# Biases folded into weight rows, states centred by TensorE, new routing and a new tick table in a recurrence with top-2 experts

### What does this kernel compute?

```python
x = x + _layernorm(_L0_ffn_ref(...))                    # closed by this stage
x = x + _layernorm(_L1_attn_ref(_layernorm(x), ...))    # recurrence over 512 steps
x = x + _layernorm(_L1_ffn_ref(_layernorm(x), ...))     # experts
# recurrence, per step:
h_tilde = tanh(c_t + r_t * (u * s));  s = z_t * s + (1 - z_t) * h_tilde
# experts:
scores = softmax(xt @ Wg + bg);  topk_probs, topk_idx = top_k(scores, 2)
h  = gelu(einsum('nd,edh->enh', xt, W1) + b1)           # H = 512
eo = einsum('enh,ehd->end', h, W2) + b2
out = topk_probs[0] * eo[topk_idx[0]] + topk_probs[1] * eo[topk_idx[1]]
```

### What was edited?

- The experts' inner bias b1 and the gate's bias bg become the last row of W1 and Wg. A normed token sums to zero, so its last element is minus the sum of the others; the token's last element is set to 1, and each weight row has the old last row subtracted. TensorE does that once at the start (eight 128x512 matmuls and one small one), ScalarE copies the results, and they go to the packed weights in memory. With no bias per partition left, the gelu of a unit is one 128x512 activation and no longer four of 128x128.
- The states are turned by a matmul with a centring matrix, not by a plain transpose, so they arrive centred. The rows of x are centred early and their mean is added back later by GpSimd, so the sums and centrings of states and tokens on VectorE are gone.
- The top 2 are found by maximum, first index and exclusion, with 128x64 operations; before, all pairs were compared with 128x512 operations.
- The counts use a scan over the token tiles on VectorE and three matmuls; before, 8 + 1 + 7 matmuls.
- The long VectorE operations of the side work inside the loop are cut in two halves on neighbouring ticks, except in the last block's norms; GpSimd takes over one of the two z tables.
- All side work has new ticks; a unit starts every 4 ticks (before 5).

```diff
+        ROUTE = ("den", "recip", "probs", "best0", "eq0", "rank0", "chosen0", "mask0", "rest", "best1", "eq1", "rank1",
+                 "chosen1", "mask1", "sel", "cum")
+        PLACE = ("over", "tiles", "upto", "start", "place", "mslot", "slot_f", "slots", "passed", "owner_f", "owner")
+
+        def plan(last):
+            s = 1 if last else 2
+            at = {"turn": 0, "square0": 4, "var0": 7, "rs0": 7 + s, "scale0": 11 + s, "add": 11 + 2 * s,
+                  "square1": 11 + 3 * s, "var1": 14 + 3 * s, "rs1": 14 + 4 * s, "scale1": 18 + 4 * s}
+            if last:
+                at = {"turn": 0, "square0": 4, "var0": 6, "rs0": 7, "scale0": 10, "add": 11, "square1": 12, "var1": 14,
+                      "rs1": 15, "scale1": 18}
+            t = at["scale1"] + s
+            at |= {"tokens": t + 1, "copy0": t + 3, "copy1": t + 4, "logits": t + 5, "max": t + 8, "shift": t + 9,
+                   "exps": t + 10}
+            at |= {name: t + 14 + n for n, name in enumerate(ROUTE)}
+            t += 14 + len(ROUTE)
+            at |= {"count": t + 1}
+            at |= {name: t + 4 + n for n, name in enumerate(PLACE)}
+            t = at["slots"]
+            at |= {"scatter": t + 1, "fetch": t + (18 if last else 36)}
+            at |= {"units": max(at["fetch"] + 10, 0 if not last else 126)}
+            return at
+
+        SPU = 4
+        WHEN = [plan(i == NB - 1) for i in range(NB)]
+        for i in range(NB):
+            at = WHEN[i]
+            end = at["units"] + SPU * (SLOTS - 1)
+            at |= {"whole": at["scatter"] + 20, "gather": end + 16, "weigh": end + 46, "r_square": end + 62,
+                   "r_var": end + 64, "r_rs": end + 69, "r_scale": end + 74, "finish": end + 79, "store": end + 80}
+        TICKS = NB * P + WHEN[NB - 1]["store"] + 1
...
+        P_AT = [None, 2, 84, P + 84]
+        P_STEPS = {"y_total": (0, 18), "y_centre": (2, 20), "y_square": (4, 22), "x_total": (4, 24), "x_centre": (6, 26),
+                   "y_var": (8, 30), "y_rs": (10, 32), "y_scale": (13, 35), "x_add": (15, 37), "x_square": (17, 39),
+                   "x_var": (22, 42), "x_rs": (24, 44), "x_scale": (28, 47)}
...
+            sp.dma_start(last_m[:, :], c_last).then_inc(loaded, 16)
+            sp.dma_start(raw1[:, 0:E // 2, :], w1_in[0:E // 2].rearrange("e d h -> d e h")).then_inc(loaded1, 16)
+            sp.dma_start(raw1[:, E // 2:E, :], w1_in[E // 2:E].rearrange("e d h -> d e h")).then_inc(loaded1, 16)
...
+            sp.wait_ge(new1_sb, E)
+            sp.dma_start(pack_d[:, 0:P - 1, 0:H].rearrange("e p h -> p e h"), new1[0:P - 1, :, :]).then_inc(packed1, 16)
...
+            sp.dma_start(pack_d[:, P - 1, 0:H], b1_in).then_inc(packed, 16)
+            sp.dma_start(pack_d[:, :, 2 * H:ROW], b2_in.unsqueeze(1).to_broadcast([E, P, P])).then_inc(packed, 16)
+            sp.wait_ge(wg_sb, 1)
+            sp.dma_start(wg_t[P - 1:P, :], bg_in.unsqueeze(0)).then_inc(wg_all, 16)
...
+                half = z[:, n % 2, 0:P, 4 * h:4 * h + 4]
+                pool.wait_ge(z_sb, GB * n + h + 1)
+                pool.tensor_scalar(mul[:, n % 2, 1:P + 1, 4 * h:4 * h + 4, S_], half, -0.5, 0.5, ALU.mult, ALU.add)\
+                    .then_inc(zc_sb, 1)
+                pool.tensor_scalar(half, half, 0.5, 0.5, ALU.mult, ALU.add).then_inc(zh_sb, 1)
+
+            def whole_x(i):
+                Xi = X[:, 8 * i:8 * i + 8, :]
+                pool.wait_ge(normed, 2 * i + 2)
+                pool.wait_ge(x_whole, i)
+                pool.tensor_scalar(x_mean[:, :], x_total[:, i, :], 1.0 / P, None, ALU.mult).then_inc(x_meant, 1)
+                pool.wait_ge(x_meant, i + 1)
+                pool.tensor_tensor(Xi, Xi, x_mean[:, :].unsqueeze(2).to_broadcast([P, B, P]), ALU.add).then_inc(x_whole, 1)
...
                 for t in range(B):
-                    mm = pe.transpose(ps[:, T_N + t // 4, P * (t % 4):P * (t % 4) + P],
-                                      link[:, 1:P + 1, t:t + 1, S_:S_ + 1].rearrange("p t b s -> p (t b s)"),
-                                      ident[:, :])
+                    mm = pe.matmul(ps[:, T_N + t // 4, P * (t % 4):P * (t % 4) + P],
+                                   link[:, 1:P + 1, t:t + 1, S_:S_ + 1].rearrange("p t b s -> p (t b s)"),
+                                   centre_m[:, :], start=True, stop=True)
...
             def count(i):
-                pe.wait_ge(selected, i + 1)
+                pe.wait_ge(summed_up, i + 1)
                 at = T_N + 1
-                rows = sel[:, :, :].rearrange("p t e -> p (t e)")
-                for t in range(B):
-                    pe.matmul(ps[:, at, 0:E], ones[:, :], sel[:, t, :], start=(t == 0), stop=(t == B - 1))
-                pe.matmul(ps[:, at, B * E:2 * B * E], earlier[:, :], rows, start=True, stop=False)
-                for t in range(1, B):
-                    mm = pe.matmul(ps[:, at, B * E + E * t:2 * B * E], ones[:, :], rows[:, 0:B * E - E * t],
-                                   start=False, stop=(t == B - 1))
-                mm.then_inc(counted, 1)
-
+                pe.matmul(ps[:, at, 0:E], ones[:, :], cum[:, :, B - 1], start=True, stop=True)
+                pe.matmul(ps[:, at, B * E:2 * B * E], notyet[:, :], sel[:, :, :].rearrange("p e t -> p (e t)"),
+                          start=True, stop=False)
+                pe.matmul(ps[:, at, B * E:2 * B * E], ones[:, :], cum[:, :, :].rearrange("p e t -> p (e t)"),
+                          start=False, stop=True).then_inc(counted, 1)
+
+            for e in range(E):
+                pe.wait_ge(loaded1, 32)
+                pe.matmul(ps[:, e, :], last_m[:, :], raw1[:, e, :], start=True, stop=True).then_inc(new1_ps, 1)
+            pe.wait_ge(new1_sb, E)
+            pe.matmul(ps[:, 7, 0:E], last_m[:, :], wg[:, :], start=True, stop=True).then_inc(wg_ps, 1)
...
+            def state_square(i):
+                act.wait_ge(y_ps, i + 1)
+                act.wait_ge(summed, 2 * i)
+                act.activation(flat(square8[:, :, :]), ps[:, T_N:T_N + 2, :].rearrange("p a n -> p (a n)"), ACT.Square)\
+                    .then_inc(squared, 1)
+
+            def token_square(i):
+                act.wait_ge(added, i + 1)
+                act.activation(flat(square8[:, :, :]), flat(X[:, 8 * i:8 * i + 8, :]), ACT.Square).then_inc(squared, 1)
...
-            def gelu(j, k, c):
+            def gelu(j, k):
                 M = SLOTS * j + k
-                if c == 0:
-                    act.wait_ge(up_ps, M + 1)
-                    act.wait_ge(down_ps, max(0, M - 2))
-                op = act.activation(hid[:, M % 3, c, :], ps[:, T_U + M % 2, P * c:P * c + P], ACT.Gelu,
-                                    bias=ring[:, M % RING, 2 * H + c:2 * H + c + 1])
-                if c == HCH - 1:
-                    op.then_inc(hid_sb, 1)
+                act.wait_ge(up_ps, M + 1)
+                act.wait_ge(down_ps, max(0, M - 2))
+                act.activation(hid[:, M % 3, :, :].rearrange("p c n -> p (c n)"), ps[:, T_U + M % 2, :], ACT.Gelu)\
...
+            y_square(0, 0)
+            for e in range(E):
+                act.wait_ge(new1_ps, e + 1)
+                act.copy(new1[:, e, :], ps[:, e, :]).then_inc(new1_sb, 1)
+            act.wait_ge(wg_ps, 1)
+            act.copy(wg_t[:, :], ps[:, 7, 0:E]).then_inc(wg_sb, 1)
+            x_square(0, 0)
+            y_square(0, 1)
+            x_square(0, 1)
...
+            def scale_states(i, c, of):
+                r, m, last = part(c, of, B)
+                dve.wait_ge(rstd, 2 * i + 1)
+                src = ps[:, T_N:T_N + 2, :].rearrange("p a (t d) -> p (a t) d", d=P)[:, r, :]
+                scale(yn[:, r, :], src, rs[:, r], m, P, normed, last)
...
+            def scale_tokens(i, c, of):
+                r, m, last = part(c, of, B)
+                dve.wait_ge(rstd, 2 * i + 2)
+                dve.wait_ge(scattered, 256 * i)
+                scale(tok[:, r, 0:P - 1], X[:, 8 * i:8 * i + 8, :][:, r, 0:P - 1], rs[:, r], m, P - 1, normed, last)
...
+            def choose(i, n, what):
+
+                k, source = 2 * i + n, (probs8, rest8)[n]
+                if what == "best":
+                    dve.wait_ge(*((probs, i + 1), (rested, i + 1))[n])
+                    dve.wait_ge(acc_sb, max(0, i - 1))
+                    dve.tensor_reduce(wsel[:, i % 2, :, n], source[:, :, :], AX, ALU.max).then_inc(best, 1)
+                if what == "eq":
+                    dve.wait_ge(best, k + 1)
+                    dve.tensor_tensor(eq[:, :, :], source[:, :, :], by_expert(wsel[:, i % 2, :, n]), ALU.is_equal)\
+                        .then_inc(matched, 1)
+                if what == "rank":
+                    dve.wait_ge(matched, k + 1)
+                    dve.tensor_tensor(eq[:, :, :], eq[:, :, :], table(falling), ALU.mult).then_inc(ranked, 1)
+                if what == "chosen":
+                    dve.wait_ge(ranked, k + 1)
```

(93 more changed lines are left out.)

635 lines of the change are left out of this document (309 added, 326 removed).

### Where does the old version spend its time?

One profiled execution on the slowest core, in us unless ns is written; L12 is line 12 of the kernel. 1 busy time (PEld: TensorE's weight loads), 2 busy tenths in 40 slices (PEclk: granted clock), 3 DMA queues, 4 the chain that ended last, 5 costly groups with the idle time before them and its releaser, 6 DMA issues. The chain is left out here.

```text
span 1796.6 us, 35172 instructions
## 1 busy us (share of the span) xinstructions
PE 1364.7 (76%) x12005; PEld 985.2 (55%) x12005; DVE 1123.9 (63%) x2636; ACT 1007.2 (56%) x2503; POOL 714.7 (40%) x737
## 2 busy tenths in 40 slices
PE   5888848999998897999999796230358968869590
PEld 3666625666666555666666453000337767658470
DVE  4776737888887465888888464577767566651101
ACT  4666627878877235888888332343355645634250
POOL 4777655544543123544544122101221341533404
PEclk9998869999999899999999898655566857878695
DMA  2000020000000000000000000500043644745661
GB/s 57 2 2 2 2 59 1 2 2 2 2 2 2 27 1 14 2 2 2 2 2 2 1 1 18 134 0 1 6 144 118 181 142 140 227 144 175 197 210 40
DMA packets 70117, 92.95 MB, mean 52 GB/s; under 512 B 10987, under 2 KB 54453, under 8 KB 69941
## 3 DMA queue, kind: packets, MB, share of 16 engines
q1 hardware_dynamic: 65844, 82.30, 15.1%
q0 software_dynamic: 4096, 8.40, 1.5%
HBM read 76.83 MB, written 18.56 MB: 53 GB/s over the span
## 5 line engine op out<-in xcount | busy, mean ns | idle before, releaser
L610 POOL TENSOR_TENSOR lt_t_sin<-lt_raw,lt_rot 128x512 f32<-128x512 f32 x128 | 160.4, 1274 | 300.9 <-ACT lt_raw L822 288.8
L1556 ACT ACTIVATE re_add<-re_link 128x8 f32<-128x8 f32 x512 | 111.3, 217 | 186.5 <-DVE re_link L1682 177.8
L1682 DVE TENSOR_TENSOR_SCAN re_link<-re_mul,re_add 128x24 f32<-128x24 f32 x512 | 105.6, 206 | 96.7 <-ACT re_add L1556 55.3
L1391 PE MATMUL ps<-re_ring,re_hid 128*128 128x128 f32 x736 | 125.1, 325 | 53.3 <-ACT re_hid L1541 53.2
L1541 ACT ACTIVATE re_hid<-ps,re_ring 128x128 f32<-128x128 f32 x368 | 119.0, 362 | 74.6 <-PE ps L1381 74.6
L619 POOL TENSOR_TENSOR lt_t_cos<-lt_t_cos,lt_t_sin 128x1024 f32<-128x1024 f32 x64 | 151.7, 2370 | 9.2
L1381 PE MATMUL ps<-re_xgT,re_ring 128*128 128x128 f32 x736 | 128.2, 330 | 28.8 <-issue 17.7
L1391 PEld LDWEIGHTS ps<-re_ring,re_hid 128*128 128x128 f32 x736 | 113.9, 236 | 59.5 <-ACT re_hid L1541 58.7
L850 ACT ACTIVATE lt_prob<-lt_prob 128x512 f32<-128x512 f32 x128 | 80.6, 630 | 100.5 <-DVE lt_prob L982 100.5
L1381 PEld LDWEIGHTS ps<-re_xgT,re_ring 128*128 128x128 f32 x736 | 113.0, 234 | 40.9 <-issue 23.3
L670 PE MATMUL ps<-lt_wqkv,lt_hT 128*128 128x512 f32 x256 | 124.3, 609 | 6.1 <-ACT lt_hT L815 6.1
(11 more groups left out here) (263 smaller groups left out, 3613.1 us busy)
## 6 DMA issues: line engine op xcount, KB each, us to landing
re_ring<-re_pack_hbm SPq DMA_DIRECT2D x92, 578.0 KB
re_res_hbm<-re_res SPq DMA_DIRECT2D x20, 256.0 KB, 2.4
re_xg<-re_xg_hbm SPq DMA_DIRECT2D x4, 768.0 KB, 5.1
re_xg<-re_xg_hbm SPq DMA_DIRECT2D x4, 704.0 KB, 7.1
re_pack_hbm<-L_ffn_W_dram SPq DMA_DIRECT2D x1, 2048.0 KB
re_pack_hbm<-L_ffn_W_dram SPq DMA_DIRECT2D x4, 512.0 KB
out_dram<-X SPq DMA_DIRECT2D x4, 512.0 KB, 4.0
X<-L_attn_x_dram SPq DMA_DIRECT2D x3, 512.0 KB, 3.9
```

The costliest lines, as they stand in the source:

```text
L610: pool.tensor_tensor(t[:, :, :, to], u[:, :, :, frm], r[:, :, to].unsqueeze(2).to_broadcast([P, 2, LH, half]), ALU.mult)\
L1391: pe.matmul(out, hid[:, M % 3, c, :], ring[:, M % RING, H + P * c:H + P * c + P], start=(c == 0), stop=False)
L1556: act.activation(add[:, i % 2, t + 1, :, H_], link[:, t, :, A_], ACT.Tanh).then_inc(h_sb, 1)
L1682: dve.tensor_tensor_scan(row[0], row[1], row[2], 0.0, ALU.mult, ALU.add).then_inc(linked, 1)
```

### What were the times without the change?

| what | value |
|---|---|
| median of 3 runs (lowest to highest) | 1797.79 us (1793.27 to 1804.73) |
| profiled execution, its span | 1798.8 us, 1796.6 us |
| busy PE, DVE, ACT, POOL | 1364.7, 1123.9, 1007.2, 714.7 us |
| mean granted TensorE clock | 0.847 of full speed |
| gelu (L1541), 128x128 | 368 of 362 ns |
| tanh of a step (L1556), 128x8 | 512 of 217 ns |
| scan of a step (L1682), 128x24 | 512 of 206 ns |
| addition of a step (L1684), 128x8 | 512 of 178 ns |

### What was expected?

The prediction took the stage to be bound by latency, not by a busy engine: serial start, 512 recurrent steps, serial tail. It summed 1798 + 18 - 34 - 25 = 1757 us and predicted 1758 us, range 1725 to 1797.

### What happened to the run time?

Faster: a run takes 0.67% less time than it did.

The changed kernel takes 1778.75 us (median of 15 runs, 1770.72 to 1789.9), and the kernel before, in 15 runs, 1792.7 us. The ratio is 0.9933, with a 95% interval of 0.9907 to 0.9958: 0.7% faster, where 2.2% was forecast. The profiled execution took 1770.72 us.

What follows compares the result with a forecast made beforehand.

Steps and rivals of the forecast that it cites:

- 15 to 20 us less per block in three blocks: Loop: removed sums, centrings and most counting matmuls, plus halved VectorE operations, save 15 to 20 us per block in three blocks.
- Cutting long VectorE operations in halves: Loop: halving the long VectorE operations lets them fit the gaps; counted within the 15 to 20 us per block.
- About 20 us returned: units every four ticks crowd TensorE, and gathers queue behind scatters: Loop: crowded TensorE, and gathers behind scatters on GpSimd holding VectorE, give back about 20 us, leaving net -34 us.
- The start costs 18 us: Start: ScalarE's copies of eight rewritten weight tables precede the second half's norm, so the steps start 18 us later.
- some 15 us for their load: Start: the weight copies wait for a 2 MB load, some 15 us at 134 GB/s, and eight matmuls.
- The shorter norm, routing and counting save about 25 us in the tail: Tail: after the recurrence, shorter norm, routing and counting should save about 25 us.
- The 80 us between block 1's gather and the last scatter: Tail: the last scatter lands at about 1661.5 us, 80 us after block 1's gather began landing.
- +18, -34 and -25 us: Forecast differences of the changed stage: start +18 us, loop -34 us net, tail -25 us.

### Why the forecast of 2.2% was wrong, and the kernel is 0.7% faster

The stage that changes has three parts: the start (up to the first recurrent step), the loop (512 steps) and the tail.

**The main cause.** The change takes about 41 us out of the recurrent loop, and its own new tick table gives 28.8 us of it back: the gathers (indirect transfers that fetch the experts' results) stand where GpSimd's queue is still full of a scatter, and VectorE, which runs the recurrence, waits at the readers for 12.4 and 9.0 us, and at an early norm for 7.0 us. With the gathers, their readers and one early norm moved to later ticks, and a third buffer for the weights of the results, which this needs, the loop fell from 408.5 to 379.7 us, while the loop of the kernel before was 421.2 us. The stage as a whole fell by 20.5 us, as one gather then stood behind the loop and the tail grew by 5.8 us.

- *"15 to 20 us less per block in three blocks."* The mechanism was right and the size near: 41.5 us in three blocks, 13.8 us each (421.2 to 379.7 us), with units every four ticks, and some 50 us, 16.6 us each, by the estimate of the next point, without their crowding. Undoing parts one at a time shows of what: 12.9 us the counts, 16.3 us the sums and centrings (put back as idle work), 7.8 us the single gelu, together 37.0 us; the new routing and the z table that went to GpSimd were not undone. Cutting long VectorE operations in halves, which the forecast counted on, is worth nothing that shows: with whole ones the loop took 408.0 us. The loop before, which the forecast took for 426 us, was 421.2 us.
- *"About 20 us returned: units every four ticks crowd TensorE, and gathers queue behind scatters."* This is the step that failed. Both happened, but some 37 us were returned, nearly twice the forecast. The queue alone returned 28.8 us. The crowding returned some 8 us, an estimate: with five ticks in the changed kernel its loop took 378.3 us with a wait of 7.0 us for GpSimd still in it, so some 371 us without, beside 379.7 us with four ticks and the gathers moved. The steps waited 37.8 and 47.3 us for tanh in these two, and ScalarE's gelus 4.4 and 14.3 us for TensorE. In the kernel before, units every four ticks and nothing else changed left the loop as it was (421.7 beside 421.2 us): the steps waited 9.7 us longer for tanh and 9.0 us less for the counts and the turned states, and in the changed kernel the wait for the counts was gone already. The spacing also made the queue: the gathers' ticks follow the last unit, so four ticks moved them 22 ticks forward, onto the scatters.
- *"The start costs 18 us."* It cost 10.3 us. The rewritten weights were forecast to wait some 15 us for their load; it landed about 9 us into the stage, and the matmuls began at 12.0 us, when the last of the small tables had landed. Even these 10.3 us were no cost of rewriting the weights: with two squares put ahead of the copies on ScalarE and a third in their middle, the start took 37.6 us, beside 38.8 us before the change.
- *"The shorter norm, routing and counting save about 25 us in the tail."* The last scatter did land 20.7 us sooner after the loop's end (67.8 and 88.5 us), but the tail shrank by 17.4 us, and that goes with the units: with five ticks the changed kernel's tail is 223.9 us, as long as before (223.6 us), and four ticks alone in the kernel before gave 192.7 us. In the changed kernel the square of block 2's results stood on ScalarE behind only three of block 3's units and held the others for 21.0 us; with that square moved behind 16 of them the tail took 186.0 us. The 80 us between block 1's gather and the last scatter, which the forecast names, begin at the gather's last piece (1581.63 us) and not at its first, which was issued at 1562.04 us; the 25 us were not worked out from them.

In sum, +10.3, -12.7 and -17.4 us make the -19.8 us of the two traces, where +18, -34 and -25 us had been forecast. The start and the tail were off by 7.7 and 7.6 us in opposite directions, which cancel by luck, so the miss of the whole is that of the loop. Most of what was lost was order, not work: with the start reordered, the gathers and the square moved and two stores put later, the same operations took 1717.27 us, 4.6% less than before.

What stays open: how much of the tail's 17.7 us between four and five ticks is the units themselves and how much the later gathers and squares, since the table moves all of them at once. The granted clock of TensorE in the tail differs too: 0.75 in the kernel before and 0.82 with four ticks there, where TensorE was busy for 135.0 and 121.4 us with the same number of matmuls. No run separates the clock from the order.

### What carries over to other kernels?

When many engines run in program order and a sequential loop shares one of them, the price of side work is what it makes that engine wait for, so each reader in the loop needs a look at the queue that feeds it, with the time of that queue's longest run of work (here 20.6 us of indirect transfers, 40 steps). A saving in work should be followed by a check of every wait that is new, since a tick table that is derived from one number can move readers onto a full queue. Undo the numbers of a schedule singly: here one of them, on the kernel before, was worth at least as much as the whole change (1.2% and 0.7%).

### What did the runs show of the hardware?

- An indirect transfer of 128 rows of 512 bytes held GpSimd for 0.99 to 1.00 us (the medians of all traces) with 0.30 us ahead of the next. So 16 in a row mostly took 20.2 to 20.9 us, and 23.6 us where other work ran between them.
- Turning states by a matmul with a centring matrix left 16 matmul records where eight transposes stood:

```profile
L1477 PE MATMUL ps<-re_centre_m,re_link 128*128 128x128 f32 x16 | 4.3, 458 | 15.3 <-DVE re_link L1803 15.3
```

  In block 0 TensorE had stood idle for 15 to 22 us before the turning. There the 16 records took 4.29 us at a granted clock of 0.56, and the eight transposes of the kernel before 1.97 us (421 ns each) at 0.50, which is the level of 1.2 GHz. In its later blocks, with no idle time before them and a clock of 1.00 (2.4 GHz), the transposes took 276 ns each. The Trainium skill says in "Perfetto Trace Analysis", section Transposes, that a logical transpose should use the transpose and not a standard matmul. The trace agrees on the cost of the turning itself (the scans that open a block waited 11.4 us with the matmul, 4.3 us with transposes); here the matmul does the centring too, which would cost VectorE some 8 us in the loop, an estimate from the 16.3 us that two such pairs of sum and centring took.
- A gelu of 128x512 without a bias took 592 ns. Four of 128x128 took 4 x 362 ns with a bias per partition and 4 x 276 ns without. The Trainium skill, "ScalarE: Activation LUTs", section Rules for kernel authors, gives about 0.3 us per activation with the bias as a pointer and about 0.83 ns per element; the estimate from it for a 128x128 gelu with a bias is 0.41 us, and 0.36 us was measured. That row has no figure for a form without a bias; here the bias came to 0.09 us (362 and 276 ns).
